# Rank product on ScalarE, second expert layer read in place, expert programs written out

### What does this kernel compute?

```python
logits = xf @ router_w
gate_vals, idx = jax.lax.top_k(logits, K)          # K = 2
gates = jax.nn.softmax(gate_vals, axis=-1)
out = jnp.zeros_like(xf)
for e in range(E):                                  # E = 8, D = 128, F = 512
    h = jax.nn.relu(xf @ w1[e] + b1[e]) @ w2[e] + b2[e]
    y = _layernorm(xf + h, gamma[e], beta[e])
    w = jnp.sum(jnp.where(idx == e, gates, 0.0), axis=-1)
    out = out + w[:, None] * y
```

### Which lines change?

- The multiplication by the row number moves from GpSimd to ScalarE, as two scaled copies for each step.
- The second layer's weights, b2, gamma and beta are no longer copied for each tile: TensorE and VectorE read them in `arena`, at an address that comes from the tile's expert number. Each engine loads that number into a register itself, TensorE once for each tile and VectorE twice.
- The rows gathered have six buffers in place of four. VectorE adds the gathered rows to the PSUM result, and then b2 in a second instruction; GpSimd only gathers.
- The programs of TensorE, ScalarE and VectorE for the expert stage are written out for all tiles. TensorE and VectorE wait for the resident table themselves.

```diff
@@ -53,6 +53,7 @@
     W12 = 2 * F + FT
     W3 = F + 3 * D
     NK = RR // N2
+    XR = 6
     assert D == P and CH == 2 and RR % N2 == 0 and V < P and F % P == 0 and RR * TOPK < 1 << 20
 
     ctx = ExitStack()
@@ -72,7 +73,7 @@
 
         x_hi, x_lo = (early.enter_context(nc.sbuf_tensor(n, [P, 2, N2], F32R, side="right")) for n in ("x_hi", "x_lo"))
         up_w = early.enter_context(nc.sbuf_tensor("up_w", [P, 4, W12], F32R, side="right"))
-        down_w = early.enter_context(nc.sbuf_tensor("down_w", [P, 4, W3], F32, side="right"))
+        rows_w = early.enter_context(nc.sbuf_tensor("rows_w", [P, 4 * W3], F32, side="right"))
         region = [early.enter_context(nc.sbuf_tensor("early", [P, REGION - 4 * N2 - 4 * (W12 + W3)], F32, side="right"))]
         xrow_r = up_w[:, :, 0:2 * D].rearrange("p q (j d) -> p q j d", j=2)
         place = [0]
@@ -168,7 +169,7 @@
         ssq = take([V, 4, GA])
         sdv_h = take([V, 4, GA])
         rstd_h = take([V, 4, GA])
-        spare = down_w[0:V, :, :].rearrange("v q w -> v (q w)")[:, 0:7 * GA * D].rearrange("v (q j d) -> v q j d", q=7, j=GA)
+        spare = rows_w[0:V, 0:7 * GA * D].rearrange("v (q j d) -> v q j d", q=7, j=GA)
         h1rows, crows = spare[:, 0:4], spare[:, 4:7]
         tok_i = take([B, T], I32)
 
@@ -218,8 +219,7 @@
 
         phase()
         hrows = take([P, NTILE, D])
-        xg = take([P, 4, 2, D])
-        xb = take([P, 2, N2])
+        xg = take([P, XR, 2, D])
         pre = take([P, 2, N2])
         yrow = take([P, 4, 2, D])
         hid = take([P, 2, FT, N2])
@@ -304,9 +304,9 @@
 
 
 
-        names = """cut_ok m_xa f_nb f_tail f_pw x_hit x_tile x_hotp ld_att ld_w1 w1_cut ld_ffn ld_rout ld_h const_ok zero_ok tok_ld tok_r tok_b tok_used dchain e_var
+        names = """gx0 gx1 gx2 gx3 gx4 gx5 cut_ok m_xa f_nb f_tail f_pw x_hit x_tile x_hotp ld_att ld_w1 w1_cut ld_ffn ld_rout ld_h const_ok zero_ok tok_ld tok_r tok_b tok_used dchain e_var
             e_sd e_ln e_pe e_cp e_tanh e_exp e_cnt e_cnta e_den e_rden w_tr w_trc at_w at_num at_h at_c at_sq at_ss at_sd at_rs at_x at_t at_s r_lg r_gd r_ge row_st0 row_st1 x_mask x_cnt x_hot x_hotu x_slot ring0 ring1 ring2
-            ring3 ld_d0 ld_d1 ld_d2 ld_d3 ga0 ga1 ga2 ga3 st0 st1 st2 st3 f_tr n_hi n_lo f_up f_relu f_dn f_xb n_sum n_bn
+            ring3 ga0 ga1 ga2 ga3 st0 st1 st2 st3 f_tr n_hi n_lo f_up f_relu f_dn f_xb n_sum n_bn
             n_var n_sd f_ug f_y g_ha n_rs g_x g_tx g_cx s_raw s_v s_e s_l s_dt f_st f_sdm m_xn m_xt m_xtc m_1 m_gel
             m_2 m_res m_fin row_st2 row_st3 cz0 cz1 k_bn k_br k_brc k_cb k_ms k_cv k_dec k_dtf k_dtp k_dts k_e0 k_eg
             k_egx k_fin k_gt k_hg k_hgc k_hot k_m k_mask k_out k_p k_pw k_rs k_s k_seg k_sq k_st k_stc k_t1 k_thb
@@ -357,6 +357,10 @@
         def held(eng, value):
 
             return value if isinstance(value, int) else eng.snap(value)
+
+        def expert_part(e, lo, n):
+
+            return down_t[:, bass.ds(e, 1), lo:lo + n].rearrange("p a w -> p (a w)")
 
         TAPS_LEFT = TAPS - 1
         COUNT_DVE = B // 2 - 4
@@ -409,8 +413,6 @@
                 e = sp.value_load(tile_ei[0:1, k:k + 1], min_val=0, max_val=E - 1)
                 wait_past(sp, "f_relu", 2 * (k - 3))
                 sp.dma_start(up_w[:, r:r + 1, :].bitcast(F32), up_t[:, bass.ds(e, 1), :]).then_inc(S[f"ring{r}"], 16)
-                wait_past(sp, "f_y", k - 3)
-                sp.dma_start(down_w[:, r:r + 1, :], down_t[:, bass.ds(e, 1), :]).then_inc(S[f"ld_d{r}"], 16)
 
             def expert_sp(m, r, valid):
                 k = 4 * m + r
@@ -525,29 +527,14 @@
                 g.indirect_dma_start(out=dst, out_offset=None, in_=src,
                                      in_offset=bass.IndirectOffsetOnAxis(ap=rows, axis=0)).then_inc(S[sem], 16)
 
-            for c in range(NTILE // 2):
-                o, n = 4 * (c % 2), 2 * c
-                pool.wait_ge(S["x_hit"], c + 1)
-                wait_past(pool, "x_hotu", c - 1)
-                g.tensor_tensor(hi_row[:, o:o + 4, :].rearrange("p (s n) w -> p s n w", s=TOPK), hi_hot[:, o:o + 4, :].rearrange("p (s n) w -> p s n w", s=TOPK),
-                                row_id[:, n:n + 2].unsqueeze(1).unsqueeze(3).to_broadcast([P, TOPK, 2, NSL]), ALU.mult).then_inc(S["x_hotp"], 1)
-
             for q in range(4):
                 pool.wait_ge(S[f"row_st{q}"], ROWS_BEFORE[q])
             pool.wait_ge(S["x_slot"], 1)
-            for i in range(NX + 2):
-                if i < NX:
-                    wait_past(pool, "f_tr", i - 3)
-                    wait_past(pool, "f_xb", i - 3)
-                    for j in range(2):
-                        gather(xg[:, i % 4, j, :], xd, slot_row[:, 2 * i + j:2 * i + j + 1], f"ga{i % 4}")
-                k = i - 2
-                if k >= 0:
-                    pool.wait_ge(S[f"ga{k % 4}"], 32 * (k // 4 + 1))
-                    pool.wait_ge(S[f"ld_d{k % 4}"], 16 * (k // 4 + 1))
-                    wait_past(pool, "n_sum", k - 1)
-                    g.tensor_tensor(xb[:, k % 2].rearrange("p (j d) -> p j d", d=D), xg[:, k % 4],
-                                    down_w[:, k % 4, F:F + D].unsqueeze(1).to_broadcast([P, 2, D]), ALU.add).then_inc(S["f_xb"], 1)
+            for i in range(NX):
+                wait_past(pool, "f_tr", i - XR + 1)
+                wait_past(pool, "f_xb", i - XR + 1)
+                for j in range(2):
+                    gather(xg[:, i % XR, j, :], xd, slot_row[:, 2 * i + j:2 * i + j + 1], f"gx{i % XR}")
 
             for q in range(4):
                 pool.wait_ge(S[f"st{q}"], 16 * ((NX + 3 - q) // 4))
@@ -759,29 +746,31 @@
 
             def down(t, s, count):
                 pe.wait_ge(S["f_relu"], 2 * t + 2)
-                pe.wait_ge(S[f"ld_d{s}"], 16 * (count + 1))
-                wait_past(pe, "n_sum", t - 1)
+                e = pe.value_load(tile_ei[0:1, t:t + 1], min_val=0, max_val=E - 1)
+                wait_past(pe, "f_xb", t - 1)
                 for j in range(2):
                     for ft in range(FT):
                         last = mm(bank[4 + s % 2][:, j * D:(j + 1) * D], hid[:, s % 2, ft, j * P:(j + 1) * P],
-                                  down_w[:, s, ft * D:(ft + 1) * D], start=(ft == 0), stop=(ft == FT - 1))
+                                  expert_part(e, ft * D, D), start=(ft == 0), stop=(ft == FT - 1))
                 last.then_inc(S["f_dn"], 1)
 
             def expert_pe(m, r, valid):
                 k = 4 * m + r
                 if valid(0):
-                    pe.wait_ge(S[f"ga{r}"], 32 * (m + 1))
+                    pe.wait_ge(S[f"gx{k % XR}"], 32 * (k // XR + 1))
                     wait_past(pe, "n_lo", k - 1)
                     for j in range(2):
-                        last = t.transpose(bank[6 + r % 2][:, j * P:(j + 1) * P], xg[:, r, j, :], ident[:, :])
+                        last = t.transpose(bank[6 + r % 2][:, j * P:(j + 1) * P], xg[:, k % XR, j, :], ident[:, :])
                     last.then_inc(S["f_tr"], 1)
                 if valid(1):
                     up(k - 1, (r - 1) % 4, turn(m, r, 1))
                 if valid(2):
                     down(k - 2, (r - 2) % 4, turn(m, r, 2))
 
+            pe.wait_ge(S["ld_ffn"], 16 * N_FFN)
             pe.wait_ge(S["x_slot"], 1)
-            rolling(pe, expert_pe, NX, 4, 2)
+            for k in range(NX + 2):
+                expert_pe(k // 4, k % 4, lambda lag: lag <= k < NX + lag)
 
             b = 0
             for k in range(NTILE + 1):
@@ -1032,6 +1021,16 @@
             act.wait_ge(S["ld_rout"], 16 * N_ROUT)
             a.activation(a_neg[:, :], alog_bc[:, :], ACT.Exp).then_inc(S["s_l"], 1)
 
+            for c in range(NTILE // 2):
+                o = 4 * (c % 2)
+                act.wait_ge(S["x_hit"], c + 1)
+                wait_past(act, "x_hotu", c - 1)
+                for j in range(2):
+                    last = a.activation(hi_row[:, o:o + 4, :].rearrange("p (s n) w -> p s n w", s=TOPK)[:, :, j, :],
+                                        hi_hot[:, o:o + 4, :].rearrange("p (s n) w -> p s n w", s=TOPK)[:, :, j, :], ACT.Copy,
+                                        scale=row_id[:, 2 * c + j:2 * c + j + 1])
+                last.then_inc(S["x_hotp"], 1)
+
             def expert_act(m, r, valid):
                 k = 4 * m + r
                 if valid(0):
@@ -1055,7 +1054,8 @@
                         a.activation(sdv[:, s, :], agg[:, s, :, 1], ACT.Sqrt, bias=eps_ffn[:, :]).then_inc(S["n_sd"], 1)
 
             act.wait_ge(S["w_trc"], 3)
-            rolling(act, expert_act, NX, 4, 3)
+            for k in range(NX + 3):
+                expert_act(k // 4, k % 4, lambda lag: lag <= k < NX + lag)
 
             def combine_act(m, r, valid):
                 k = 4 * m + r
@@ -1355,24 +1355,28 @@
                     v.tensor_tensor(x_lo[:, r % 2, :], bank[6 + r % 2][:, 0:N2], x_hi[:, r % 2, :].bitcast(F32), ALU.subtract).then_inc(S["n_lo"], 1)
                 if valid(3):
```

(16 more changed lines are left out.)

### Where does the old version spend its time?

One profiled execution on the slowest core, in us unless ns is written; L12 is line 12 of the kernel. 1 busy time (PEld: TensorE's weight loads), 2 busy tenths in 40 slices (PEclk: granted clock), 3 DMA queues, 4 the chain that ended last, 5 costly groups with the idle time before them and its releaser, 6 DMA issues. The chain is left out here.

```text
span 1119.3 us, 27336 instructions
## 1 busy us (share of the span) xinstructions
PE 960.2 (86%) x6319; PEld 840.6 (75%) x6319; DVE 938.8 (84%) x2599; ACT 687.3 (61%) x1983; POOL 860.3 (77%) x1197
## 2 busy tenths in 40 slices
PE   7893599899713249999999999999999999997998
PEld 4353489888712238899999999999999999996676
DVE  7888657677757768999999999999999999997786
ACT  7640055555412246777777777777777777775886
POOL 5671667666377728999999999999999999996553
PEclk9999999999955559999999999999999999998899
DMA  8223159999634410000000000000000000000234
GB/s 222 63 87 133 44 202 323 341 339 339 212 96 133 127 57 21 20 20 19 18 18 18 18 18 18 18 18 18 18 17 17 18 18 17 17 18 6 76 110 115
DMA packets 89092, 95.33 MB, mean 85 GB/s; under 512 B 9426, under 2 KB 75132, under 8 KB 89052
## 3 DMA queue, kind: packets, MB, share of 16 engines
q1 hardware_dynamic: 84252, 85.05, 23.6%
q0 software_dynamic: 4800, 9.84, 3.5%
HBM read 25.37 MB, written 24.90 MB: 45 GB/s over the span
## 5 line engine op out<-in xcount | busy, mean ns | idle before, releaser
L1514 DVE SCALAR_TENSOR_TENSOR late<-bank,tap_col,late 128x255 f32<-128x255 f32 (+2 forms) x384 | 154.8, 472 | 0.0
L1504 DVE SCALAR_TENSOR_TENSOR late<-bank,tap_col,late 128x255 f32<-128x255 f32 (+2 forms) x192 | 92.1, 480 | 9.4 <-ACT late L1129 4.8
L525 POOL DMA_INDIRECT early<-xd,slot_row x82 | 79.5, 969 | 21.2 <-issue 14.0
L525 POOL DMA_INDIRECT early<-yd,pos_u x68 | 64.2, 944 | 30.4 <-issue 16.2
L611 POOL TENSOR_TENSOR late<-late 128x512 f32<-128x512 f32 x64 | 81.7, 1276 | 6.7 <-DVE late L1561 3.9
L766 PE MATMUL bank<-down_w,early 128*128 128x128 f32 x656 | 80.9, 278 | 0.0
L1049 ACT ACTIVATE early<-bank,up_w 128x256 f32<-128x256 f32 x164 | 68.7, 474 | 19.4 <-PE bank L756 19.3
L766 PEld LDWEIGHTS bank<-down_w,early 128*128 128x128 f32 x656 | 77.9, 194 | 0.0
L791 PE MATMUL bank<-ident,early 128*128 128x128 f32 x34 | 15.2, 448 | 71.8 <-ACT xT L1072 57.2
L1121 ACT ACTIVATE late<-bank,bias_col,tap_col 128x256 f32<-128x256 f32 x64 | 36.2, 565 | 63.0 <-PE bank L922 62.8
L1040 ACT CAST x_hi<-bank 128x256 fp32r<-128x256 f32 x41 | 15.3, 373 | 96.7 <-PE bank L776 96.5
(11 more groups left out here) (298 smaller groups left out, 3428.2 us busy)
## 6 DMA issues: line engine op xcount, KB each, us to landing
up_w<-arena SPq DMA_DIRECT2D x41, 514.0 KB
down_w<-arena SPq DMA_DIRECT2D x41, 448.0 KB, 4.0
out<-late SPq DMA_DIRECT2D x32, 256.0 KB, 2.3
rows_r<-sd SPq DMA_DIRECT2D x64, 102.0 KB
yd<-early SPq DMA_DIRECT2D x41, 128.0 KB, 4.2
sd<-up_w SPq DMA_DIRECT2D x34, 128.0 KB
late<-late SPq DMA_DIRECT2D x64, 64.0 KB, 1.9
hd<-down_w SPq DMA_DIRECT2D x16, 136.0 KB
```

The costliest lines, as they stand in the source:

```text
L525: g.indirect_dma_start(out=dst, out_offset=None, in_=src, in_offset=bass.IndirectOffsetOnAxis(ap=rows, axis=0)).then_inc(S[sem], 16)
L1504: v.scalar_tensor_tensor(out=acc[:, s, 2, j:T], in0=P_BC[:, 0:T - j], scalar=tap_col[:, 2, TAPS - 1 - j:TAPS - j], in1=acc[:, s, 2, j:T], ...
L1514: v.scalar_tensor_tensor(out=acc[:, s, n, j:T], in0=P_X[:, n * T:(n + 1) * T - j], scalar=tap_col[:, n, TAPS - 1 - j:TAPS - j], in1=acc[:, ...
```

### How fast was the old version?

| what | value |
|---|---|
| median of three runs | 1119.41 us (1118.87 to 1122.56) |
| profiled execution, its time / its span | 1121.03 us / 1119.3 us |
| busy share of the span: PE, DVE, ACT, POOL | 86%, 84%, 61%, 77% |
| rank product | about 105 to 133 us of the span |
| expert stage | about 133 to 305 us |
| PE in 240 to 260 us | 19.14 us busy of 20, granted clock 1.00 |
| one ScalarE rounding copy, 128x256, line 1040 | 373 ns |
| one GpSimd addition of b2, 128x256, line 549 | 736 ns |
| DMA of the first / second layer's weights | 41 x 514 KB / 41 x 448 KB |

### What did the forecast say?

VectorE was taken to bound the expert stage: 0.85 us x 41 tiles = 35 us more, with 8 us less from the rank product before it, makes 27 us more: 1146 us, range 1093 to 1168.

### Faster or slower?

New time over old: 1.0022, so close to no change.

The changed kernel takes 1121.78 us (median of 20 runs, 1120.22 to 1124.55) against 1119.37 us (20 runs) for the kernel before: ratio 1.0022, 95% interval 1.0012 to 1.0032. It is slower by 2.4 us, which is less than 0.3%. Two large movements lie behind that.

| mark | before | after | moved |
|---|---|---|---|
| list of row numbers written (end of the rank product) | 132.61 | 124.03 | -8.6 |
| first gather of the combine stage | 309.08 | 311.12 | +2.0 |
| from the one to the other (expert stage) | 176.47 | 187.09 | +10.6 |
| rest of the span | 810.2 | 811.1 | +0.9 |
| span | 1119.3 | 1122.2 | +2.9 |

The account below looks back on a forecast made before the run.

Parts of the forecast that it names:

- The rank product: 17 steps before the expert stage: with the product on ScalarE, 1.05 to 1.10 us a step, 8 us off.
- VectorE bounds the expert stage: Expert stage, 41 tiles: VectorE's chain of 3.5 us plus exposed loads makes 4.8 us a tile, 35 us more.
- the price of a register load: Loading the expert number into a register costs about 1.1 us, taken from the queue that does so before the change.
- what the loads leave exposed: VectorE's two loads a tile: at most 0.4 and 0.6 us hidden, so 1.2 to 1.5 us stay exposed.
- the addresses made from the register: VectorE's operands in the expert stage: the prediction gave no cost for addressing them from a register.
- the DMA limit: Expert stage: weight copy holds tiles at about 4.0 us; without it TensorE alone could do about 3.6, 16 us off.
- The strongest way to the other side: Expert stage: loads much shorter or run ahead unseen, tiles 3.6 us, kernel 1096 us; chance of faster 0.38.
- The fear that TensorE's clock falls in longer gaps: Expert stage: TensorE's clock could fall in the longer gaps and cost more; no size or separate chance given.

### Why the prediction missed

**The main cause of the measured outcome.** Gains of 9.0 and 14.7 us and costs of 21.9 and 5.3 us nearly cancel. The rank product on ScalarE gives 9.0 us: alone in the kernel before, it brought 1118.4 to 1109.3 us. The second layer in place, six row buffers and both additions on VectorE, but without its register loads and computed addresses, give another 14.7 us: 1094.6 us. VectorE's two register loads for each tile take 21.9 us of that back (1116.5 us with the loads alone restored), and the addresses made from them 5.3 us more: 1121.8 us. How the 27.2 us divide holds for this order of putting back; the other order was not run. In the kernel without them a tile takes 3.47 us, with them 4.11 us, and the kernel before had 3.91 us.

**The rank product: right.** An estimate of 1.05 to 1.10 us a step and 8 us in all was given; a step took 1.08 us and the list of row numbers came 8.6 us earlier. VectorE's comparison took 0.49 us beside ScalarE where it took 1.03 us beside GpSimd. The Trainium skill, page "SBUF — State Buffer", section "SBUF: two separate sides", states that a VectorE instruction with two SBUF inputs and a GpSimd instruction that reads SBUF exclude each other at a shared port pair, while ScalarE has its own; by that rule the comparison should shrink when the product leaves GpSimd, and the trace agrees.

**VectorE bounds the expert stage: right.** ScalarE waited 47.2 us of 100 us for VectorE's statistics and GpSimd 45.0 us for its addition, and leaving VectorE's second addition out brought 1121.8 to 1106.6 us.

**The step that failed: the price of a register load, 1.1 us, and with it what the loads leave exposed.** The prediction took 1.1 us from SyncE's queue, where an issue with the load followed the one before by 1.80 us in place of 0.64 us. It let the instructions ahead hide 0.4 us of one load and 0.6 us of the other, so that 1.2 to 1.5 us stay exposed and a tile takes 4.8 us. On VectorE a load was much shorter: in the changed kernel its record, the profile's own entry for it, took 0.31 us in the median (0.30 to 0.68 us), and from its start to the start of the instruction behind it there were 0.63 us. Along VectorE's chain the two loads left 0.11 and 0.18 us exposed (between the starts of the instructions around them 0.56 and 0.71 us with loads and addresses, 0.45 and 0.53 us with neither). So 0.52 and 0.45 us of them were hidden, together 0.97 us, and the prediction had allowed 1.0 us. The hiding was thus right in its sum, though not in how it was shared out, and the price was wrong: two loads at 0.63 us less the same 1.0 us leave 0.3 us, where two at 1.1 us leave 1.2 us. The load that the price came from had a record of 0.87 us, and on SyncE their length varied widely in the kernel before (180 to 280 us):

```profile
L409 SPq TENSOR_LOAD <-tile_ei x26: 272/829/1469, 181.7 to 279.6; - x26
```

A price near 1.1 us does come up on VectorE, but in other places. With the first of its two loads made twice in a row, a tile took 1.03 us more, as the repeated load had a record of 0.87 us in the median. In the first tile, where VectorE stands still until the load, the addition starts 2.90 us after the second layer's first matmul with the load (137.96 to 140.86 us) and 1.99 us without it (137.94 to 139.93 us), so 0.91 us, with a record of 0.55 us. What makes a load long or short was not tried. The Trainium skill, page "DMA: Bandwidth & Descriptors", section "Latency and other measured facts", gives `tensor_load` a floor of about 600 ns. The records of VectorE's loads here lie below that floor, at 0.31 us in the median, and the measurement decides.

The prediction also put the addresses made from the register at nothing. They cost 0.31 us in the chain, and 5.3 us of the kernel's time beyond the loads. In all the chain went from 3.43 us without loads and addresses (3.5 us predicted) to 4.03 us, by 0.60 us and not by 1.2 to 1.5 us. So 35 us were forecast for the expert stage and 10.6 us came.

How a load can be hidden at all is seen in where it starts. The first one stands behind the rounding subtraction in VectorE's program, and starts 0.08 us before it; the second starts 0.07 us after the first half of the last pair, before the other half. The Trainium skill, page "Perfetto Trace Analysis", section "DVE / Act Engine Instruction", describes how the sequencer hands an instruction to a queue and goes on to the next while the first still waits; these starts fit that.

**Taken as one step: the DMA limit.** The prediction said that the weight copy held a tile at about 4.0 us and that TensorE alone could do about 3.6 us. Measured were 3.91 us in the mean and 3.41 us. The copy was only a part of the limit: with the second layer in place for TensorE alone, and GpSimd still adding b2, the kernel took 1116.4 us and still had 11 of 40 tiles of 4 us and more; TensorE's wait for gathered rows did not fall (6.2 us of 100 us before, 6.9 us then). With the whole change but no register loads or computed addresses on VectorE they are gone: behind the first tile (4.65 us), the longest takes 3.78 us. There GpSimd does nothing but gather, and into six buffers. Which of the two does it was not tried apart. That the programs are written out, without loops, was not tried by itself either.

**The rivals.** The strongest way to the other side had the loads much shorter or wholly unseen, and 1096 us. Its premise was half true, as the loads were much shorter than 1.1 us, but 0.60 us a tile of loads and addresses stayed in the chain. Without them the kernel takes 1094.6 us, so the gain that stood behind them was sized well. The fear that TensorE's clock falls in longer gaps did not come true: with one load more for each tile on VectorE, TensorE was busy 76.18 of 100 us and the granted clock stayed 1.00.

### What carries over to other kernels?

An index read from memory into a register has no single price. Its record took 0.31 us in the median on VectorE in the changed kernel, 0.87 us right behind another load, and 0.27 to 1.47 us on SyncE. Take the price from the engine and the place where the load will stand, and give a range where only another engine's is at hand. The timeline leaves such loads out, but the view by line shows them. A load for each tile left TensorE's short tiles at 3.41 us, while two of them on VectorE, with their addresses, took back 27 us, as VectorE then sets the pace. Fewer loads on it, or the numbers loaded a tile ahead, would be the next thing to try; neither was run. When a change moves work onto a different engine, add up that engine's chain from start to start, holes included, and do not go by its busy time: VectorE read 77% busy and was the bound.

### What did the runs show of the hardware beyond expectation?

- Costs in a serial chain do not add: removing VectorE's second addition took 0.58 us out of the chain and shortened a tile by 0.39 us, and fixing the addresses took out 0.31 us and brought 0.18 us in the mean. Both times a register load became longer: over all tiles the second one's record has a median of 0.31 us in the changed kernel, 0.51 us without the addition and 0.42 us with fixed addresses.
- A register load was no fixed cost: on VectorE its record took between 0.30 and 1.00 us over the runs, from the same array.
- An operand whose address comes from a register cost VectorE 0.06 to 0.13 us at each of three places.
- Where TensorE alone read in place, its register load stood behind the first layer's 12 matmuls in the program. Its record took 0.50 us in the median, and the short tiles stayed at 3.41 us.
